# First layer of a two-layer decoder: two token loads, the identity on another queue, GpSimd's cast moved, unread TensorE products

**Profile.** One profiled execution on the slowest core, in us unless ns is written; L12 is line 12 of the kernel. 1 busy time (PEld: TensorE's weight loads), 2 busy tenths in 40 slices (PEclk: granted clock), 3 DMA queues, 4 the chain that ended last, 5 costly groups with the idle time before them and its releaser, 6 DMA issues.

```text
span 488.6 us, 14119 instructions
## 1 busy us (share of the span) xinstructions
PE 422.0 (86%) x5646; PEld 277.1 (57%) x5646; DVE 364.3 (75%) x906; ACT 269.8 (55%) x399; POOL 162.8 (33%) x297
## 2 busy tenths in 40 slices
PE   1898789789869999878897888789989999999996
PEld 0545456565336666436665566545554556776775
DVE  4484667778798888755868868567666785999995
ACT  1421556553546777265666656445455576767763
POOL 6103242312348778442433233222333011111110
PEclk9999899999899999988999999799999998999999
DMA  8000000000011114000000000000000000121101
GB/s 267 5 1 12 10 20 19 19 2 1 16 34 34 50 58 134 1 3 1 3 3 1 3 3 1 3 15 11 23 3 1 3 13 33 44 80 52 43 1 44
DMA packets 9066, 13.10 MB, mean 27 GB/s; under 512 B 1450, under 2 KB 7474, under 8 KB 9010
## 3 DMA queue, kind: packets, MB, share of 16 engines
q1 hardware_dynamic: 9012, 12.32, 8.1%
HBM read 11.79 MB, written 0.52 MB: 25 GB/s over the span
## 4 chain that ended last, share of the span: by engine, by line
PE 61%; DVE 26%; ACT 5%; issue 4%; POOL 3%; DMA 1%; DVEq 0%; POOLq 0%; ACTq 0%
DVE smax L1375 10%; PE bk L905 6%; PE sc L847 4%; PE bk L898 3%; PE bk L1218 3%; PE bk L1228 3%; PE bk L1220 3%; PE sc L1078 3%; PE sc L1079 3%; PE sc L1080 3%; DVE inv_sum L1390 3%; PE bk L881 2%; PE bk L949 2%; DVE xn L1290 2%; DVE gated L1717 2%
## 5 line engine op out<-in xcount | busy, mean ns | idle before, releaser
L1375 DVE TENSOR_REDUCE smax<-sc 128x8 f32<-128x1024 f32 x64 | 78.1, 1220 | 57.6 <-PE sc L847 57.5
L620 ACT ACTIVATE probs<-sc 128x1024 f32<-128x1024 f32 x64 | 65.1, 1025 | 56.3 <-PE sc L847 56.2
L1705 DVE SCALAR_TENSOR_TENSOR x_all<-bk,comb,x_all 128x128 f32<-128x128 f32 x192 | 53.7, 344 | 1.4 <-PE bk L1228 1.3
L542 POOL TENSOR_TENSOR gated_lo<-gated,gated_hi 128x512 f16<-128x512 f32 x36 | 41.7, 1159 | 28.8 <-ACT gated_hi L701 27.5
L736 ACT ACTIVATE probs<-sc,w 128x512 f32<-128x512 f32 x64 | 40.9, 686 | 16.8 <-PE sc L1080 16.7
L1783 DVE TENSOR_TENSOR p_lo<-probs,p_hi 128x1024 f16<-128x1024 f32 x32 | 38.5, 1224 | 3.3 <-ACT p_hi L743 2.7
L898 PE MATMUL bk<-probs,v_pad 128*32 128x128 f32 x1024 | 37.2, 289 | 3.9 <-issue 2.0
L449 POOL TENSOR_TENSOR w_lo<-w,w_hi 128x1024 f16<-128x1024 f32 x8 | 17.1, 2133 | 62.5 <-ACT w_hi L616 62.5
L847 PE MATMUL sc<-qmT,qkT 32*128 32x128 f16 x512 | 25.0, 216 | 14.4 <-DVE smax L1375 13.6
L639 ACT ACTIVATE qmT<-bk 128x512 f16<-128x512 f16 x32 | 19.1, 597 | 32.4 <-PE bk L881 32.4
L635 ACT ACTIVATE qkT<-bk 128x1024 f16<-128x1024 f16 x32 | 32.6, 1020 | 7.9 <-PE bk L826 7.9
(11 more groups left out here) (254 smaller groups left out, 1068.4 us busy)
## 6 DMA issues: line engine op xcount, KB each, us to landing
w<-in_w SPq DMA_DIRECT2D x8, 514.0 KB, 3.6
w<-in_w SPq DMA_DIRECT2D x18, 192.0 KB, 2.4
wd<-in_wd SPq DMA_DIRECT2D x1, 644.0 KB
x_all<-in_x SPq DMA_DIRECT2D x1, 512.0 KB, 4.1
ctxT<-in_ctx_t SPq DMA_DIRECT2D x4, 128.0 KB, 3.2
ctx_tok<-in_ctx SPq DMA_DIRECT2D x4, 128.0 KB, 2.1
mask_in<-in_mask SPq DMA_DIRECT2D x4, 128.0 KB, 2.5
out<-x_all SPq DMA_DIRECT2D x1, 512.0 KB, 3.2
```

What stands on the lines that cost most here:

```text
L542: pool.tensor_tensor(gated_lo[:, k % DEPTH, :], gated[:, k % DEPTH, :], gated_hi[:, k % DEPTH, :], ALU.subtract).then_inc(c_glo, 1)
L620: act.activation(probs[:, n % 2, half, :], sc[half][:, :], ACT.Exp, scale=HD ** -0.5).then_inc(u_exp, 1)
L1375: dve.tensor_reduce(smax[:, s, 8 * half:8 * half + 8], sc[half][:, :].rearrange("p (h k) -> p h k", k=S), X, ALU.max).then_inc(u_max, 1)
L1705: op = dve.scalar_tensor_tensor(x_all[:, bb, :], (bk4, bk5)[k % 2][:, b * 128:(b + 1) * 128], w, x_all[:, bb, :], ALU.mult, ALU.add)
```

**Starting point.**

- median of 3 runs: 491.53 us (491.34 to 491.69)
- span of the profiled execution: 488.6 us
- busy share of the span: PE, DVE, ACT, POOL: 86%, 75%, 55%, 33%
- granted TensorE clock, mean of the span: 0.970
- granted TensorE clock, 0 to 40 us: 1.00 in every stretch read
- TensorE busy, 0 to 8 us and 8 to 13 us: 0 us and 2.10 us
- mean busy share of the DMA engines, 2 to 12 us: 93% or more in each 2 us
- first xn operation begins, L794 begins: 8.06 us, 14.64 us
- VectorE, bias subtraction L1325: begins at 20.98 us, takes 2.47 us
- first gated product on VectorE (L1331) begins: 24.38 us

**Computes.**

```python
x = x + _L0_attn_ref(_layernorm(x, axis=-1), W_in, W_val, W_q, W_mix, W_rout, W_up, W_gate, W_down,
                     logit_decay, initial_state)
# inside: four decaying state groups driven by sigmoid and silu projections of x, read with a gate from W_q
# and with softmax weights from W_mix, then
rec_out = jnp.einsum('bsa,ha->bsh', read, W_rout)
up = jnp.einsum('bsh,lh->bsl', x, W_up)
gate = jax.nn.silu(jnp.einsum('bsh,lh->bsl', x, W_gate))
local = jnp.einsum('bsl,hl->bsh', up * gate, W_down)
return rec_out + local
```

**Change tried.** The tokens come in two loads of four sequences, each with its own semaphore, and the statistics of each half wait for their own load. The identity is loaded from ScalarE's queue with a semaphore of its own. GpSimd's bias cast, and the clearing behind it, wait until all eight normalised rows are written. TensorE issues 18 f16 products of 128 x 512 on a tile of ones ahead of the first transposes, 3 ahead of the second four, and 2 behind those; nothing reads their results, which lie in `bk7`.

```diff
--- before.py
+++ after.py
@@ -216,7 +216,8 @@
         own = lambda a: a.rearrange("p (i c) -> p i c", c=40)[:, :, 0:HD]
 
 
-        ld_x, ld_wa, ld_wb, ld_const = (sem(n) for n in ("ld_x", "ld_wa", "ld_wb", "ld_const"))
+        ld_wa, ld_wb, ld_const, ld_ident = (sem(n) for n in ("ld_wa", "ld_wb", "ld_const", "ld_ident"))
+        ld_x = [sem("ld_x_a"), sem("ld_x_b")]
         ld_ctx_t, ld_ctx, ld_mask = ([sem(f"{n}_{k}") for k in "ab"] for n in ("ld_ctx_t", "ld_ctx", "ld_mask"))
         wait_held, wait_held_p = sem("wait_held"), sem("wait_held_p")
         ld_w0 = [sem("ld_w0a"), sem("ld_w0b"), sem("ld_w0c")]
@@ -344,8 +345,9 @@
 
         @block.sync
         def _(sp):
-            sp.dma_start(x_all[:, :, :], A["x"].rearrange("b s d -> s b d")).then_inc(ld_x, 16)
-            sp.dma_start(ident[:, :], A["ident"]).then_inc(ld_const, 16)
+            for h in range(2):
+                half = slice(HALF * h, HALF * (h + 1))
+                sp.dma_start(x_all[:, half, :], A["x"][half].rearrange("b s d -> s b d")).then_inc(ld_x[h], 16)
             sp.dma_start(wa[:, :], A["wa"]).then_inc(ld_wa, 16)
             sp.dma_start(decay_in[:, :], A["decay"]).then_inc(ld_wa, 16)
             sp.dma_start(bias_in[:, :], A["bias"].partition_broadcast(2)).then_inc(ld_const, 16)
@@ -428,7 +430,8 @@
             pool.memset(k_seg[:, :, :].rearrange("p s (h c) -> p s h c", c=SLOT)[:, :, :, 30:32], MAX_SCALE)
             rsqrt(0, 4)
             rsqrt(1, 4, at=4)
-            pool.wait_ge(ld_const, 48)
+            pool.wait_ge(xn_done, B)
+            pool.wait_ge(ld_const, 32)
             pool.sem_inc(wait_held_p, 1)
             pool.tensor_copy(bias_hi[:, :], bias_in[:, :]).then_inc(made, 1)
             pool.memset(v_pad[:, :, :, :], 0.0)
@@ -583,6 +586,7 @@
                 act.activation(xT_hi[:, t], bank, ACT.Copy).then_inc(x_hi, 1)
 
 
+            act.dma_start(ident[:, :], A["ident"]).then_inc(ld_ident, 16)
             evac_xT(xnT_all[:, 0:512], bk4[:, :], 1)
             evac_xT(xnT_all[:, 512:1024], bk5[:, :], 2)
             act.wait_ge(a_sub, 1)
@@ -782,9 +786,19 @@
                 pe.matmul(dst, ones_h[:, :], bias[:, at:at + width], start=True, stop=True)
 
 
-            pe.wait_ge(ld_const, 48)
+            def run_ahead(count):
+
+                for _ in range(count):
+                    pe.matmul(bk7[:, :].rearrange("p (g q) -> p g q", g=G), ones_f[:, :],
+                              ones_f[:, :].unsqueeze(1).to_broadcast([128, G, S]), start=True, stop=True)
+
+            pe.wait_ge(ready, 1)
+            run_ahead(18)
+            pe.wait_ge(ld_ident, 16)
             transposes(bk4[:, :], 0, 4)
+            run_ahead(3)
             transposes(bk5[:, :], 4, 4, at=4)
+            run_ahead(2)
             pe.wait_ge(ld_wa, 32)
             W = {name: wa[:, k * D:(k + 1) * D] for k, name in
                  enumerate(("in", "val", "gate", "q", "up", "rout", "down"))}
@@ -1291,8 +1305,9 @@
                                       scale[:, at + k:at + k + 1], ALU.subtract, ALU.mult).then_inc(xn_done, 1)
 
 
-            dve.wait_ge(ld_x, 16)
+            dve.wait_ge(ld_x[0], 16)
             norm_stats(0, 4, 0)
+            dve.wait_ge(ld_x[1], 16)
             norm_stats(4, 4, 1, at=4)
             norm_apply(0, 4, 0)
             norm_apply(4, 4, 1, at=4)
@@ -1318,7 +1333,8 @@
                 op = dve.tensor_copy(mix_rep[:, b, :].rearrange("p (n c) -> p n c", n=NS),
                                      mix_e[:, b, :].unsqueeze(2).to_broadcast([128, NS, D // NS]))
             op.then_inc(a_mix, 1)
-            dve.wait_ge(ld_const, 48)
+            dve.wait_ge(ld_const, 32)
+            dve.wait_ge(ld_ident, 16)
             dve.tensor_copy(ident_h[:, :], ident[:, :])
             dve.tensor_copy(ident_b[:, :], ident[:, :])
             dve.wait_ge(made, 1)
```

**Outcome.** Run time went down by 1.4%.

The changed kernel took 484.52 us at the median of 4 runs (483.36 to 485.85), against 491.43 us (489.52 to 491.69) for the kernel before in the same comparison. The ratio is 0.9862, 95% interval 0.9831 to 0.9893, which is 5 to 8 us. The profiled execution took 485.42 us, with a span of 483.6 us against 488.6 before.

A forecast was written before the change was run, and what follows sets the result against it. The prediction took the first layer as one serial chain through load, layer norm, transposes and TensorE, with VectorE then the limit; load 0.9, cast 2.3 and pace 3.2, less 0.3, took 491.5 to 485.4 us, range 483.6 to 488.4.

The forecast's parts named there:

- Load: First token load: with half the bytes it lands about 0.9 us earlier than 4.86 us, moving statistics and rstd: -0.9 us.
- Cast: Second four xn operations: with the bias cast behind them, the last three take about 1.1 us instead of 3.47: -2.3 us.
- Start of TensorE's work: TensorE before the transposes: 18 unread products start at about 1 us, end near 7; mix products begin at 11.3 us.
- The 0.3 us set aside for a transpose delayed by unread products: Transposes on TensorE: unread products may delay one, so 0.3 us is taken off the summed gain of 6.4 us.
- TensorE's pace: Mix products 1.8 us instead of 3.55, eight projection records 3.4 instead of 5.64: 4.0 us less, 3.2 counted.
- VectorE as the new limit: Bias subtraction (2.47 us) and ScalarE's table loads precede the first gated product, 7.3 us after mix products begin, against 9.7.
- The sum: Whole kernel: 0.9 + 2.3 + 3.2 = 6.4, less 0.3, so 491.5 - 6.1 = 485.4 us.
- Unread products at half pace until 8.7 us: Most likely miss, on TensorE: mix products begin at about 12.6 us instead of 11.3; then about 488 us.
- An identity that lands only when the loads drain: Strongest way to slower: identity lands near 12.5 us, mix products start near 16, time 493 us; slower given 0.03.

**Why the forecast came out right, and where one of its terms was wrong.**

The forecast was 485.4 us, range 483.6 to 488.4; the kernel took 484.52 us against 491.43, ratio 0.9862 with the interval 0.9831 to 0.9893. The main cause of the measured gain is that GpSimd's bias cast, and the clearing of `v_pad` behind it, no longer run beside VectorE's normalising (xn). Moved alone in the kernel before, these two brought the first read-out product (the first of those that end the first sublayer) 2.4 us forward (30.21 to 27.80 us) and the ratio to 0.9932. Put back alone in the changed kernel, they cost 5.5 us there (24.71 to 30.23) and left a ratio of 0.999 (0.9971 to 1.0010): without this part the other parts gave nothing that could be measured. The two token loads and the unread products each gain as well, once the cast is out of the way: without either, the read-out began 1.1 or 1.6 us later. Below, the mix products are the small products of four columns that come first behind the transposes, and the projections are the products of 512 columns behind them.

- **Load.** The forecast had the first half of the tokens 0.9 us earlier. The statistics began at 4.26 us instead of 5.00, 0.74 us. With one load put back, alone, the read-out came 1.13 us later and the time was 486.37 us; that load landed at 5.24 us, later than the 4.86 of the kernel before. Right, within 0.2 us.
- **Cast.** The forecast was 2.3 us from the second four xn operations. They took 1.11 us instead of 3.53, and the cast and the clearing moved alone gave 2.4 us at the read-out. The size was right. The 1.11 us that the forecast read "with GpSimd quiet" were not quite that: GpSimd's small steps of rstd ran from 8.25 to 9.62 us, beside the last three of those four, and held none of them. The forecast named the cast alone, though its 2.04 us end at 11.86 us and xn ran on to 13.13 in the kernel before: one operation, of 2.02 us, was held beside the cast, and the last two, of 1.26 and 1.07 us, beside the clearing behind it. The change moves both, so the sum did not suffer. That their place would also decide how long TensorE stays at its low clock was not forecast: with them back, the granted clock was 0.50 from 13 to about 23 us instead of from 12.6 to 16, and 3.0 of the 5.5 us lost lie there.
- **Start of TensorE's work.** The forecast put the first mix product at 11.3 us; it began at 11.19. The 18 unread products were to end near 7; they ended at 7.44, and the first transposes waited for xn and not for them. The 0.3 us set aside for a transpose delayed by unread products was not needed: without the three and two around the transposes the mix products began at 11.29 with statistics that began 0.10 later too, so at the same distance. And the stretch from the last xn operation to the mix products shrank by 0.35 us (1.51 to 1.16), which stood in no term.
- **TensorE's pace, the term that was mis-sized.** The step said: with mix products and projections at full pace 4.0 us are saved, of which 3.2 count because VectorE becomes the limit. The stretch from the mix products to the read-out shrank from 15.57 to 13.52 us, 2.05, and taking the unread products out cost only 1.62 us there. The mix products did speed up, from 3.55 to 2.22 us (forecast 1.8). The first eight projection records went only from 5.64 to 4.91 us instead of 3.4. The step assumed that a pace once reached is kept. The granted clock instead fell to 0.50, its 1.2 GHz level, at about 12.6 us, after 5 us in which TensorE had f32 transposes, products of four columns and five unread products, and returned to 1.00, 2.4 GHz, at about 16. With one unread f16 product of 512 columns ahead of each mix product the clock stayed at 1.00 in the one execution profiled, and those records took 3.68 us where the same view has 5.05 for the changed kernel.
- **VectorE as the new limit.** The forecast put the first gated product on VectorE 7.3 us behind the start of the mix products, against 9.7 before. These two differ by 2.4 us and not by the 3.2 that were counted, and the forecast does not say where the other 0.8 come from; with 2.4 it would have been 486.2 us. Measured were 8.0 us (11.19 to 19.19). In the changed kernel the chain still ran through TensorE. In the run whose clock stayed at 1.00 it ran through VectorE's 2.4 us bias subtraction, and the read-out began only 0.34 us earlier. So the forecast limit is real, but stood behind the clock.
- **The sum.** At the read-out 5.5 us were gained where the forecast says 6.1. The timed medians differ by 6.9 us, with an interval of 5 to 8 us, and the spans of the two profiled executions by 5.0. The nearness of 485.4 to 484.52 is in part luck: up to the mix products 3.45 us were gained where the terms of the sum give 2.9 (0.9 + 2.3 - 0.3), behind them 2.05 instead of 3.2, and the two misses partly cancel; the rest is scatter of the runs.
- **The ways to miss.** Unread products at half pace until 8.7 us: they reached full pace at about 5.7. An identity that lands only when the loads drain: the transposes began at 7.81 us, right behind the first xn operation.

The Trainium skill, "TensorE: Matmul & The Clock Gate", "What's actually happening", says that the throttled state is the default and activity releases it. The trace agrees: unread products 0.43 us apart to 5.70 us, then six weight loads in 1.24 us. Its section "PE-mode transpose" says that transposes do not count as busy in the same way. The fall of the granted clock at 12.6 us, behind the transposes and during the mix products, fits that, but no run separated the transposes from the four-column products. The five unread products around the transposes changed nothing (24.82 without them, 24.71 with them); the eight among the mix products did.

**What to carry to other kernels.**

Look at what GpSimd does beside a short VectorE chain on the critical path: here a 2 us cast held one 0.35 us operation for 2 us, the clearing behind it held two more, and one wait across the engines freed them and delayed nothing that the chain of waits shows. The pace that filler products had raised did not last through the real work behind them here (the clock was back at 0.50 some 5 us later), so judge them by the granted clock of the stretch that follows, and again whenever an unrelated delay moves that stretch. Parts of a change need not add: measured together with the others, the place of the cast and the clearing was worth 5.5 us at the read-out, alone 2.4.

**What the runs showed of the hardware that was not expected.**

- With GpSimd's work ahead again, one VectorE operation beside the cast lasted 2.02 us against a median of 0.345, about as long as the cast (2.03 us), and the next two, 1.26 and 1.07 us, ended just behind the clearing of 1.23 us that followed it. The cast itself was hardly slower for it (1.99 us alone).
- The granted clock reads 1.00 from the start of every trace, also where the pace is half: 16 records of the mix products took 3.55 us at a reading of 1.00 in the kernel before, and 3.55 us at a reading of 0.50 in the changed kernel with the cast ahead again. Ahead of the first change of the reading, the durations tell the level.
- TensorE was busy 3.65 of the 4 us from 8 to 12 us in the changed kernel, and its clock fell at 12.6 all the same. In the run with an unread product ahead of each mix product it was busy for the same 3.65 us there, and the clock did not fall in the execution profiled.
